# Vision tower, 8 images in a software pipeline: each pass starts with the gathers of the older image's kept tile, and the back waits for that tile's store

**Trace summary.** One profiled execution on the slowest core, in us unless ns is written; L12 is line 12 of the kernel. 1 busy time (PEld: TensorE's weight loads), 2 busy tenths in 40 slices (PEclk: granted clock), 3 DMA queues, 4 the chain that ended last, 5 costly groups with the idle time before them and its releaser, 6 DMA issues. The chain is left out here.

```text
span 14324.7 us, 127441 instructions
## 1 busy us (share of the span) xinstructions
PE 9013.3 (63%) x33792; PEld 5752.2 (40%) x33792; DVE 8973.5 (63%) x27112; ACT 5477.8 (38%) x12847; POOL 8160.7 (57%) x8204
## 2 busy tenths in 40 slices
PE   5754456676657666676667766676666766443376
PEld 3432223453435433454334433454334444332254
DVE  2266664667756676667856676666756677666623
ACT  1123332445434443444434443344424444333321
POOL 0037774677547673677636774577736776577700
PEclk6575556555765567555765557555675557555566
DMA  0012222222122212222122222122122221222210
GB/s 17 3 41 56 60 54 62 62 66 62 43 64 68 66 49 52 62 68 63 48 57 64 64 60 59 49 68 67 50 56 59 67 64 40 70 72 67 55 37 9
DMA packets 839532, 787.77 MB, mean 55 GB/s; under 512 B 627218, under 2 KB 672115, under 8 KB 838724
## 3 DMA queue, kind: packets, MB, share of 16 engines
q0 software_dynamic: 262400, 537.92, 14.3%
q1 hardware_dynamic: 576358, 241.20, 7.1%
HBM read 688.05 MB, written 90.49 MB: 54 GB/s over the span
## 5 line engine op out<-in xcount | busy, mean ns | idle before, releaser
L1710 POOL DMA_INDIRECT rows<-in_k_table,gidx x8192 | 8153.0, 995 | 5428.9 <-issue 2423.6
L1695 ACT ACTIVATE rows<-rows,wnow 128x128 f32<-128x128 f32 x8192 | 2575.5, 389 | 1569.3 <-DMA rows<-in_k_table,gidx 1555.1
L725 PE MATMUL psum<-kT,qT 64*128 64x512 f32 (+11 forms) x2880 | 1649.4, 835 | 743.9 <-DVE part_max L827 664.7
L827 DVE CUSTOM_DVE_ANT_0 probs<-psum,strip 128x512 f32<-128x512 f32 (+5 forms) x1440 | 755.1, 543 | 1704.1 <-PE psum L725 1696.0
L738 PE MATMUL psum<-sb_c_ident,probs 128*128 128x128 f32 (+2 forms) x4320 | 1072.0, 381 | 626.6 <-ACT turned_probs L797 395.5
L797 ACT COPY turned_probs<-psum 128x512 f32<-128x512 f32 (+3 forms) x1152 | 545.3, 473 | 2066.5 <-PE psum L738 2064.8
L1828 DVE TENSOR_REDUCE kv_tile<-rows 128x128 f32<-128x1152 f32 x512 | 1080.9, 2111 | 313.3 <-ACT rows L1695 173.0
L738 PEld LDWEIGHTS psum<-sb_c_ident,probs 128*128 128x128 f32 (+2 forms) x4320 | 685.9, 208 | 1428.9 <-issue 999.0
L1831 DVE TENSOR_REDUCE rows<-rows 128x128 f32<-128x1024 f32 x512 | 969.2, 1893 | 273.0 <-ACT rows L1695 147.3
L752 PE MATMUL psum<-v_h,turned_probs 128*128 128x65 f32 x4608 | 977.2, 375 | 126.7 <-DVE y_h L857 125.5
L752 PEld LDWEIGHTS psum<-v_h,turned_probs 128*128 128x128 f32 x4608 | 961.1, 301 | 153.3 <-issue 127.4
(11 more groups left out here) (447 smaller groups left out, 14519.7 us busy)
## 6 DMA issues: line engine op xcount, KB each, us to landing
rows<-in_k_table,gidx POOLq DMA_INDIRECT x8192, 2.5
dram_kv<-kv_tile SPq DMA_DIRECT2D x64, 512.0 KB
q_h<-dram_q SPq DMA_DIRECT2D x128, 256.0 KB
k_h<-dram_kv SPq DMA_DIRECT2D x128, 256.0 KB
dram_qpk<-qpkT SPq DMA_DIRECT2D x32, 576.0 KB
qt<-dram_qpk SPq DMA_DIRECT2D x72, 256.0 KB
dram_y<-y_h SPq DMA_DIRECT2D x64, 288.0 KB
y_all<-dram_y SPq DMA_DIRECT2D x8, 2304.0 KB, 11.0
```

What stands on the lines that cost most here:

```text
L725: nc.tensor.matmul(psum[0:rows, r:r + b - a], qT[part, tile(t)], kT[part, a:b], start=True, stop=True).then_inc(*scored.up())
L827: nc.vector.tensor_tensor_reduce(hb.probs[p % 2][0:rows, a:b], psum[0:rows, r:r + b - a], mask, 1.0, LOWEST, ALU.add, ALU.max, accum_out=h ...
L1695: ins = nc.scalar.activation(row(n, k), row(n, k), ACT.Copy, scale=wnow[:, t % 2, h, n % 4 * 4 + k:n % 4 * 4 + k + 1])
L1710: nc.gpsimd.indirect_dma_start(out=row(n, k), out_offset=None, in_=io["k_table"], in_offset=bass.IndirectOffsetOnAxis(ap=gidx[:, t % 2, h, ...
```

**Old kernel.**

- time, median of 3: 14334.05 us
- the profiled execution: 14326.5 us, span 14324.7 us
- PE busy: 9013.3 us (63%)
- DVE busy: 8973.5 us (63%)
- POOL busy: 8160.7 us (57%)
- ACT busy: 5477.8 us (38%)
- all groups of indirect gathers on POOL: 8192 gathers, 8153.0 us busy
- first pass, front alone, ends: 860.2 us
- last pass, back alone: about 694 us
- mean granted TensorE clock: 0.599 of full speed

**Computes.**

```python
h = _L0_tok_ref(x, L0_tok_W)                       # patches, DFT, projection
h = jnp.concatenate([cls, h], axis=1)
h = h + _L0_attn_ref(_layernorm(h), ...)           # phasor attention
h = h + _L0_ffn_ref(_layernorm(h), ...)            # rotary attention, experts
h = h + _L1_attn_ref(_layernorm(h), ...)           # state space
h = h + _L1_ffn_ref(_layernorm(h), ...)            # product keys, below
h = h + _L2_attn_ref(_layernorm(h), ...)           # slice attention
h = h + _L2_ffn_ref(_layernorm(h), ...)            # experts
h = h + _L3_attn_ref(_layernorm(h), ...)           # one recurrent step
h = h + _L3_ffn_ref(_layernorm(h), ...)            # gated experts
```

```python
q = (x @ Wq).reshape(b, n, HEADS, DIM) * DIM ** (-0.5)
kv_scores, indices = _pk(x, Wq_pk, pk_keys)        # two top-16 of 64, then top-16 of the sums
ind = indices + offsets[None, None, :, None]
k = jnp.einsum('bnhk,bnhkd->bnhd', kv_scores, keys_table[ind])
v = jnp.einsum('bnhk,bnhkd->bnhd', kv_scores, values_table[ind])
sim = jnp.where(causal, jnp.einsum('bihd,bjhd->bhij', q, k), neg)
out = jnp.einsum('bhij,bjhd->bhid', jax.nn.softmax(sim, axis=-1), v)
```

**Modification.** Every image's eighth full tile (the last full one) is no longer gathered in the image's own gather pass but at the start of the next pass, which needs only indices and weights that lie in `gidx` and `wnow` from before. So a loop pass issues 32 groups for the kept tile of image b-2, then 224 groups for seven tiles of image b-1, with no 28 steps ahead of them; the first tile's search runs beside the kept tile's groups. The first gather pass has no kept tile: it has its 28 steps and 224 groups. The last one (no front) issues the kept tile of image 6 and all eight tiles of image 7: 288 groups. The back of a pass now reads `dram_kv` only after the kept tile is stored: its lane yields nothing until step 36 of the gather lane (or 64, with a lead), then a cost of 220, and its first load waits for the store's semaphore. `BACK_SHARE` goes from 1.0 to 0.87 where a gather lane runs, and a gather step's cost in the merge from 5.4 to 5.75.

```diff
-FRONT_SHARE, BACK_SHARE = 1.0, 1.0
+FRONT_SHARE, BACK_SHARE = 1.0, 0.87
+KEPT_WAIT = 220.0
...
-        GROUPS = (NT - 1) * PKH * 4
-
-        def gather_lane(b):
+        FULL_TILES = NT - 1
+        kept_tile = [False]
+
+        def gather_lane(b, b_kept, ends):
...
-            steps = JOB + GROUPS + 6
+            order = ([(b_kept, LAST - 1)] if b_kept is not None else []) + [(b, t) for t in range(LAST if ends else LAST - 1)]
+            LEAD = JOB if b_kept is None else 0
+            GROUPS = 32 * len(order)
+            steps = LEAD + GROUPS + 6
+
+            def behind(t):
+                return 32 * (t + len(order) - (LAST if ends else LAST - 1) + 1)
...
-                        t = n // 32 - 1
-                        sp.wait_ge(*summed(2 * PKH * (t + 1)))
-                        sp.dma_start(dram_kv[bass.ds(b, 1), t * P:(t + 1) * P].rearrange("a n h d -> (a n) (h d)"),
+                        i = n // 32 - 1
+                        of, t = order[i]
+                        sp.wait_ge(*summed(2 * PKH * (i + 1)))
+                        sp.dma_start(dram_kv[bass.ds(of, 1), t * P:(t + 1) * P].rearrange("a n h d -> (a n) (h d)"),
...
             def pool(q7):
-                for _ in range(JOB):
+                for _ in range(LEAD):
                     yield 0.0
                 for n in range(GROUPS):
-                    t, h = n // 32, n // 4 % PKH
-                    if n % 32 == 0:
+                    t, h = order[n // 32][1], n // 4 % PKH
+                    if n % 32 == 0 and (n or b_kept is None):
                         q7.wait_ge(*found(t + 1))
...
                     if t >= 2:
-                        dve.wait_ge(*scaled(32 * (t - 1)))
+                        dve.wait_ge(*scaled(behind(t - 2)))
+                    elif t == 1 and b_kept is not None:
+                        dve.wait_ge(*scaled(32))
...
             for _ in mid.stage(pool=pool, act=scalar, pe=tensor, dve=vector, sp=sync):
-                yield 3.6 if step < JOB else 5.4
+                if step == LEAD + 36:
+                    kept_tile[0] = True
+                yield 3.6 if step < LEAD else 5.75
                 step += 1
 
-        def heads(b):
+        def heads(b, kept):
...
             def sync(sp):
+                if kept is not None:
+                    sp.wait_ge(*kept)
                 load_keys(sp, 0)
...
-        def back_lane(b):
-            yield from paced(1.9, heads(b))
+        def back_lane(b, kept):
+
+            if kept is not None:
+                while not kept_tile[0]:
+                    yield None
+                yield KEPT_WAIT
+            yield from paced(1.9, heads(b, kept))
...
             if b_back is not None:
-                lanes.append((BACK_SHARE, back_lane(b_back)))
+                kept = mid.semaphore_for("kv_stored")(16) if b_mid is not None else None
+                lanes.append((BACK_SHARE if b_mid is not None else 1.0, back_lane(b_back, kept)))
             if b_mid is not None:
-                lanes.append((1.0, gather_lane(b_mid)))
+                lanes.append((1.0, gather_lane(b_mid, b_back, b_front is None)))
```

More of the change, by code:

```diff
@@ L1632, in sync @@
                                      ).then_inc(*tile_in.up(16))
-                    n = step - JOB - 3
+                    n = step - LEAD - 3
                     if n >= 32 and n % 32 == 0:
-                        t = n // 32 - 1
-                        sp.wait_ge(*summed(2 * PKH * (t + 1)))
-                        sp.dma_start(dram_kv[bass.ds(b, 1), t * P:(t + 1) * P].rearrange("a n h d -> (a n) (h d)"),
+                        i = n // 32 - 1
+                        of, t = order[i]
+                        sp.wait_ge(*summed(2 * PKH * (i + 1)))
+                        sp.dma_start(dram_kv[bass.ds(of, 1), t * P:(t + 1) * P].rearrange("a n h d -> (a n) (h d)"),
                                      kv_tile[:].rearrange("p h d -> p (h d)")).then_inc(*kv_stored.up(16))
@@ L1642, in sync @@
                                      kv_tile[0:1].rearrange("p h d -> p (h d)")).then_inc(*kv_stored.up(16))
-                        sp.wait_ge(*kv_stored(16 * NT))
+                        sp.wait_ge(*kv_stored(16 * (len(order) + 1)))
                     yield 0.0
@@ L1663, in tensor @@
                                             ident[0:1, 0:1]).then_inc(*stood.up())
-                    if step == JOB + GROUPS + 4:
+                    if step == LEAD + GROUPS + 4:
                         pe.wait_ge(*last_ix(2))
@@ L1689, in scalar @@
                         nc.scalar.activation(wgt[:], wgt[:], ACT.Exp).then_inc(*exps.up())
-                    n = step - JOB - 1
+                    n = step - LEAD - 1
                     if 0 <= n < GROUPS:
-                        t, h = n // 32, n // 4 % PKH
+                        t, h = order[n // 32][1], n // 4 % PKH
                         act.wait_ge(*landed[n % 8](64 * (n // 8 + 1)))
@@ L1818, in vector @@
                             nc.vector.tensor_scalar(last_mix[:], headrow, last_col[:], None, ALU.mult).then_inc(*last_ix.up())
-                    n = at_step - JOB - 2
+                    n = at_step - LEAD - 2
                     if 0 <= n < GROUPS and n % 2:
-                        t, h, half = n // 32, n // 4 % PKH, n // 2
+                        i, h, half = n // 32, n // 4 % PKH, n // 2
                         dve.wait_ge(*scaled(n + 1))
@@ L1825, in vector @@
                         if half % 2:
-                            if h == 0 and t:
-                                dve.wait_ge(*kv_stored(16 * t))
+                            if h == 0 and i:
+                                dve.wait_ge(*kv_stored(16 * i))
                             nc.vector.tensor_reduce(kv_tile[:, h, :], rows[:, half // 2 % 2, 8:17].rearrange("p k c -> p c k"),
@@ L1833, in vector @@
                                                     AX.X, ALU.add).then_inc(*summed.up())
-                    if at_step == JOB + GROUPS + 4:
-                        dve.wait_ge(*kv_stored(16 * (NT - 1)))
+                    if at_step == LEAD + GROUPS + 4:
+                        dve.wait_ge(*kv_stored(16 * len(order)))
                         for half in range(2):
@@ L2303, in one_pass @@
                 lane.restart()
+            kept_tile[0] = False
             lanes = []
```

**Outcome.** Run time went up by 0.8%.

The changed kernel takes 14445.65 us (median of 3 runs, 14441.07 to 14462.28) against 14334.05: ratio 1.008, with a 95% interval of 1.0057 to 1.0103. It is slower by 112 us.

What follows compares the result with a forecast made beforehand. It took POOL to bind the first gather pass and its 113 us without gathers to be removable from each loop pass. Sum: 14334 - 510 (loop) - 168 (second) + 97 (ninth) = 13753 us; predicted 13750, range 13420 to 14150.

Steps and rivals of the forecast that it cites:

- what the change removes is those 113 us: Start of each loop pass: POOL's 113 us without gathers go; the 81 us at the pass's end stay.
- 510 us less: Six loop passes: 85 us won in each, 510 us in all.
- the late start 28 us: Back of each loop pass, starting some 190 us later: in-order queues give back part of the 113 us, leaving 85.
- 75 to 80%: Loop pass after its first 200 us: PE and DVE shares, both near 70%, must rise to 75 to 80%.
- The second pass: First gather pass, bound by POOL: loses 32 of 256 groups, about 168 us less.
- The ninth: Last gather pass: gets 32 more groups and loses its lead of about 70, about 97 us more.
- The last pass: Tenth pass, a back alone, 694 us before: stays as it is.
- The rival: Loop pass: front and back bind, no denser than PE's 68%; some 50 us more each, near 14560 us; slower 0.11.

**Why the prediction was wrong.**

It forecast 13750 us, faster with a chance of 0.86; the kernel takes 14445.65 us, slower by 0.8%.

- **The step that failed: "what the change removes is those 113 us", the idle time of POOL at the start of a loop pass.** The 113 us were idle time of an engine that doesn't bind the loop pass. With half of the gathers left out of the kernel before, the loop pass went from 1650 to 1642 us only, while POOL's waits for DVE's sums rose from 135 to 793 us. With gathers that begin at once and a back that needn't wait for them, it went to 1624 us: 27 us less, not 113. The prediction had a row for this and read past it: it worked out 256 groups in 1453 us, 5.7 us each, and didn't ask what POOL waited for in them. In the second and ninth pass POOL does a group in 5.1 to 5.3 us and waits for sums for 5 us at most; in the loop pass the rest was 135 us of waits for sums.

- **The main cause of the slower time: the back's late start costs each loop pass 52 us, and the rest of the change brings it only 27.** The changed kernel's loop pass is 1676 us; with its back started at once, reading rows that don't depend on the kept tile, 1624 us; and the kernel before has 1650 us. That makes +26 us in each of six passes, 153 us in all, where 510 us less was forecast. Against that the second pass saved 131 us, and the ninth grew by 78. The prediction gave the late start 28 us (113 less 85) and held that the queues would take the back's work closer packed. They did so only a little. In the first 200 us of the changed pass PE is busy for 80 us instead of 120, and the share in the rest rose from 68% to 70% only, not to the 75 to 80% that the sum needed. With the back started at once PE does 122 us in the first 200 and has the same 70% in the rest. An estimate from these rows: 42 us of PE's work moved into the rest lengthen it, at 70%, by 60 us, near the 52 measured.

- **What sets a loop pass**, as I read it, is the merged order of three lanes in in-order streams. Adding up the costs that the lanes yield in the code, all three end at 1508 to 1512 of the merge clock after the change, and at 1508 to 1521 before. These are weights and not times: with the gather lane's end moved up to 1420 the pass got longer. DVE's work counts in it: cutting 220 us of sums from a pass of the kernel before took 102 us off, and PE's share after the first 200 us rose to 73%. Whether PE's work counts as much is not shown. The Trainium skill ("PSUM — Partial Sum Buffer", section "Engine vs sequencer instructions") says that the queues of ScalarE, VectorE and GpSimdE are strict FIFO and that matmuls start in program order; the waits here agree with that: POOL stood 277 us in the changed pass behind sums that DVE had not reached.

- **The late start and the early gathers hinder each other.** Alone, in the kernel before, the late start costs 17 us (1650 to 1667 us), not 52. Taking the lead away wins 27 us with the back at once and loses 9 (1667 to 1676 us) with the back late. A part of this has a plain reason: the late back also lets the first search finish sooner, so in that kernel gathers already begin 76 us into the pass instead of 116, and there is less lead left to win. The rest shows at a mark that all kernels have, 16 small matmuls of the back's slice attention (means over the six loop passes). Early gathers bring it forward by 60 us with the back at once (1295 to 1235 us into the pass) but by 22 us with the back late (1339 to 1317), and then give back 33 or 31 us in the stretch to the end. That the later searches and sums now stand beside the state space stage there is a reading of the order; no run isolates it, nor how the missing win before the mark divides between the shorter lead and a back packed closer into the same stretch.

- **The second pass** was forecast at 168 us less and lost 131: POOL's last gather there is at 2101 us, and the pass ends only at 2179, with the front's state space and key queries on PE in between; before, POOL's last was 37 us from the end. With 32 groups less, POOL no longer bounds it. **The ninth** was forecast at +97 and grew by 78 us, since POOL now issues from its start to 14 us before its end; the mechanism was right. **The last pass** was to stay and took 711 us instead of 695, with unchanged code and PE busy for 516 instead of 494 us at a granted clock of 0.60 instead of 0.62. The six kernels of the experiments have 706 to 717 us there, none with this stretch's code altered. The profile of before stands alone with its 695 us, so I don't count these 16 us as the change's work; what lets the clock differ is open.

- **The rival** named in the prediction was the right mechanism in the main: front and back bind the pass and can't be packed closer than the 68% of PE that the trace shows; the changed kernel reached 70%. It put the price at 50 us per loop pass and the time at 14560 us. Measured were 26 us per loop pass and 14445.65 us. It should have had more than a chance of 0.11.

- **The gather step's cost in the merge is not the fault.** With the gather step's cost at 5.4 instead of 5.75 the changed kernel took 14591.67 us, slower still; the loop pass is 1695 us. Even steps in the kernel before (5.2 each) left the loop pass at 1647 us. But a loop pass does answer to this cost, by 19 us here, so the 27 us above may be partly the 5.75's doing; the kernel before with 5.75 alone was not run.

**What to carry to other kernels.**

Where several lanes are merged at build time into in-order streams, an engine's idle stretch counts for nothing until one knows that this engine binds there: look at what it waits for in the busy stretches, and if it is the other engines' progress, filling its gap mostly moves the waiting. Cutting the engine's work in half while all waits stay is a cheap test (here 8 of 1650 us). And a dependency that makes one lane start later leaves an empty stretch on the engines that do bind: count that stretch first (here 40 us of PE's work), and look for a sign that the work can be packed closer afterwards.

**What the runs showed of the hardware that was not expected.**

POOL's pace follows the sums and not its own work: POOL did the same 1024 gathers of a pass in 1453 us or 1580 us with busy time of 1020 and 1010 us, and half of them in a pass of almost the same length. TensorE's granted clock in the last pass, with the same code, was 0.62 in the profile of the kernel before and 0.59 to 0.60 in the seven others; at 0.59 PE's busy time for its 2117 matmuls was 524.7 us and the pass 717 us, at 0.62 it was 494.3 us and 695 us.

```profile
13720.00:14436.00 716.00, 524.73 (x2117) 353.09 (x2117) 193.68 (x556) 166.53 (x273) 0.00 (x0) 0.59 0.10 22
```

This is the last pass of the kernel before with the late back, beside which the kernel before has DVE busy for 194.1 and ACT for 166.2 us there: only PE's matmuls and weight loads took longer (524.7 against 494.3 us, 353.1 against 334.2). What lets the clock differ is not shown.
